# Gelu's results kept in the up product's bank, and the second late group routed earlier

**Trace summary.** One profiled execution on the slowest core, in us unless ns is written; L12 is line 12 of the kernel. 1 busy time (PEld: TensorE's weight loads), 2 busy tenths in 40 slices (PEclk: granted clock), 3 DMA queues, 4 the chain that ended last, 5 costly groups with the idle time before them and its releaser, 6 DMA issues. The chain is left out here.

```text
span 1132.2 us, 27394 instructions
## 1 busy us (share of the span) xinstructions
PE 1022.2 (90%) x7294; PEld 781.3 (69%) x7294; DVE 895.9 (79%) x2757; ACT 964.7 (85%) x3517; POOL 786.2 (69%) x1197
## 2 busy tenths in 40 slices
PE   5899999999999999999999999999899888889700
PEld 2588888888888888888888888888654444467500
DVE  5778888889998889888888888886768756657637
ACT  6899999999999999999999999997798768677424
POOL 6665578877788877777777777777356775556644
PEclk9999999999999999999999999999999989989955
DMA  4410000100000100000000000000433322220148
GB/s 150 125 42 13 14 17 25 37 25 23 24 23 27 35 15 13 16 16 16 15 16 16 14 16 15 16 15 18 127 111 97 100 91 64 71 69 25 37 175 281
DMA packets 53849, 57.91 MB, mean 51 GB/s; under 512 B 8108, under 2 KB 42783, under 8 KB 53700
## 3 DMA queue, kind: packets, MB, share of 16 engines
q1 hardware_dynamic: 36612, 35.11, 10.3%
q0 software_dynamic: 8640, 16.87, 4.5%
q10 hardware_dynamic: 8448, 4.20, 1.3%
HBM read 33.08 MB, written 23.97 MB: 50 GB/s over the span
## 5 line engine op out<-in xcount | busy, mean ns | idle before, releaser
L753 ACT ACTIVATE squares<-unit 128x128 f32<-128x128 f32 x1024 | 274.4, 305 | 3.8 <-PE unit L1225 3.5
L565 POOL TENSOR_TENSOR roped<-roped,rope_b 128x512 f32<-128x512 f32 x132 | 175.3, 1329 | 91.7 <-DVE rope_b L1085 87.9
L753 ACT ACTIVATION_READ_ACCUMULATOR squares<-unit 128x1 f32 x1024 | 236.4, 237 | 0.0
L1567 POOL DMA_INDIRECT y_rows<-y_out,place_y x142 | 150.7, 1061 | 94.4 <-DVE y_out L1989 50.5
L1085 DVE TENSOR_TENSOR rope_b<-unit,sin_sb 128x512 f32<-128x512 f32 x256 | 174.4, 681 | 14.7 <-ACT squares L753 12.4
L731 ACT ACTIVATE probs<-scores,rr 128x256 f32<-128x256 f32 x256 | 124.8, 488 | 42.6 <-issue 29.1
L1046 DVE SCALAR_TENSOR_TENSOR acc<-pv,den,acc 128x128 f32<-128x128 f32 x448 | 146.0, 340 | 0.3
L1975 DVE TENSOR_TENSOR hid_lo<-hidden,hid_hi 128x512 f16<-128x512 f32 (+1 forms) x144 | 92.3, 684 | 66.5 <-ACT hid_hi L1675 41.8
L1312 PEld LDWEIGHTS unit<-ident_wr,roped 128*128 128x128 f32 x1024 | 117.9, 141 | 31.9 <-ACT k_t L770 13.3
L1312 PE MATMUL unit<-ident_wr,roped 128*128 128x128 f32 x1024 | 135.4, 275 | 1.3 <-POOL roped L565 1.2
L574 POOL TENSOR_TENSOR roped<-roped,rr 128x1024 f32<-128x1024 f32 x64 | 121.6, 1901 | 12.7 <-DVE roped L1120 11.9
(11 more groups left out here) (304 smaller groups left out, 3069.4 us busy)
## 6 DMA issues: line engine op xcount, KB each, us to landing
shared<-y_rows SPq DMA_DIRECT2D x16, 512.0 KB, 5.7
x_all<-in_L_attn_x SPq DMA_DIRECT2D x32, 128.0 KB, 2.1
h_late<-in_L_ffn_W SPq DMA_DIRECT2D x16, 256.0 KB
out_x<-hidden ACTq DMA_DIRECT2D x16, 256.0 KB, 3.9
rope_b<-x_rows SPq DMA_DIRECT2D x13, 258.0 KB
tile_x<-x_rows SPq DMA_DIRECT2D x12, 258.0 KB
y_rows<-y_out,place_y POOLq DMA_INDIRECT x142
ga_b<-mod_dram SPq DMA_DIRECT2D x32, 64.0 KB
```

Source lines behind the costliest of these rows:

```text
L565: pool.tensor_tensor(out=roped[parity][:, u, heads], in0=roped[parity][:, u, heads], in1=rope_b[:, u % 2, heads], op=ALU.add)\
L753: nc.scalar.activation(squares[:, c * D:(c + 1) * D], UN[0][:, c * D:(c + 1) * D], ACT.Square, accum_out=ssq[parity][:, u * H + c:u * H + ...
L1567: pool.indirect_dma_start(out=y_rows, out_offset=bass.IndirectOffsetOnAxis(ap=place_y[i % (2 * SLOTS)][:, s:s + 1], axis=0), in_=y_out[at] ...
```

**Starting point.**

| what | before |
|---|---|
| time, median of 3 | 1137.75 us (1136.29 to 1140.17) |
| the profiled execution | 1134.02 us, span 1132.2 us |
| PE, ACT, DVE, POOL busy, share of the span | 90%, 85%, 79%, 69% |
| PE, ACT, DVE, POOL busy from 840 to 870 us, of 30 us | 28.57, 26.42, 23.03, 19.26 |
| the same from 900 to 930 us | 25.86, 21.26, 19.30, 21.64 |
| granted TensorE clock in these two stretches | 1.00, 0.89 |

**Task.**

```python
h = _layernorm(x) * (1 + ca) + sa
x = x + ga * attention(h)                       # 8 heads of 128, rmsnorm and rope on q and k, causal
h = _layernorm(x) * (1 + cb) + sb
# the feed-forward layer: E = 8 experts, K = 2 of them for a token, DFF = 512
scores = softmax(h @ Wr + br); _, top_idx = top_k(scores, K)
weights = softmax(where(mask > 0, scores, -inf))
hid = gelu(einsum('btc,ecd->bted', h, W1) + b1, approximate=False)
expert_out = einsum('bted,edc->btec', hid, W2) + b2
x = x + gb * einsum('bte,btec->btc', weights, expert_out)
```

**Patch.** Gelu writes its result back over the up product in the same PSUM bank. The f16 copy and the subtraction read it there, and the up product of the next body waits for the subtraction. The f32 tiles `hidden` go; a smaller tile, `totals`, holds the sums at the end. The second late group is turned in body 1 into another bank (`YR`), its normalisation goes from ScalarE to VectorE, and its further steps come in bodies 2 to 6. Its eight row scatters go out two in each of bodies 5 to 8, without the waits that spaced GpSimd's stores; the counts and the table of the remaining tiles are made in bodies 6 to 9 in place of 9 to 12.

```diff
-        LATE_AT = {n: (n - 8,) for n in range(8, 14)} | {14: (6, 7)}
+        LATE_AT = {n: (2 * n - 10, 2 * n - 9) for n in range(5, 9)}
-        hidden = [sb(f"hidden{k}", [P, FC, BIG]) for k in range(2)]
+        totals = sb("totals", [P, 4, BIG])
...
-                if n == 10:
+                if n == 7:
                     sp.wait_ge(S["table_step"], COUNT_STEPS)
...
                     for s in range(width(i) // P):
-                        if second and s == 1:
-                            wait(pool, "x_hi_done", n + 3)
-                        elif second and s == 2:
-                            wait(pool, "gelu_done", FC * (n + 1) + 2)
-                        elif second and s == 3:
-                            wait(pool, "hid_hi_done", 2 * (n + 1) + 1)
                         pool.indirect_dma_start(
...
                         pool.wait_ge(S["late_place"], 8)
-                        wait(pool, "hid_hi_done", 2 * (n + 1) + 2)
                         for k in LATE_AT[n]:
                             late_scatter(LG * K + k)
...
                 if n == 3:
-                    late_h2()
-                elif n == 5:
+                    late_rows(1)
+                elif n == 4:
                     late_exp(1)
-                elif n == 6:
-                    late_rows(1)
...
                         wait(act, "up_done", FC * n + k + 1)
-                        if k == 0:
-                            wait(act, "hid_split", FC * (n - 1))
                         for one, cols in mine:
-                            nc.scalar.activation(hidden[parity][:, k, cols],
-                                                 UP[k // 2][:, (k % 2) * 512 + cols.start:(k % 2) * 512 + cols.stop],
-                                                 ACT.Gelu, bias=b_t[:, bass.ds(one * FC + k, 1)], scale=1.0 / WS)\
+                            of = UP[k // 2][:, (k % 2) * 512 + cols.start:(k % 2) * 512 + cols.stop]
+                            nc.scalar.activation(of, of, ACT.Gelu, bias=b_t[:, bass.ds(one * FC + k, 1)], scale=1.0 / WS)\
                                 .then_inc(S["gelu_done"], 1)
...
-                        nc.scalar.activation(hid_hi[n % RING][:, pair, 0:width(n)], hidden[parity][:, pair, 0:width(n)],
+                        nc.scalar.activation(hid_hi[n % RING][:, pair, 0:width(n)],
+                                             UP[k][:, :].rearrange("p (m t) -> p m t", t=512)[:, :, 0:width(n)],
                                              ACT.Copy).then_inc(S["hid_hi_done"], 1)
...
+            def late_h2():
+
+                dve.wait_ge(S["late_turned"], 1)
+                for k in range(2):
+                    b = NB - 2 + k
+                    nc.vector.tensor_scalar(h2_late[:, LATE - 2 + k, :], YR[:, k * T:(k + 1) * T], mod_t[:, 3, b:b + 1],
+                                            mod_t[:, 2, b:b + 1], ALU.mult, ALU.add).then_inc(S["late_h2"], 1)
...
                         for m in range(pair.start, pair.stop):
-                            nc.vector.tensor_tensor(out=hid_lo[n % RING][:, m, 0:width(n)], in0=hidden[parity][:, m, 0:width(n)],
+                            of = UP[k][:, (m % 2) * 512:(m % 2) * 512 + width(n)]
+                            nc.vector.tensor_tensor(out=hid_lo[n % RING][:, m, 0:width(n)], in0=of,
                                                     in1=hid_hi[n % RING][:, m, 0:width(n)], op=ALU.subtract)\
...
-                        wait(pe, "gelu_done", FC * parts_to(n - 1) + len(parts(n - 1)) * (k + 1) if n else 0)
+                        wait(pe, "hid_split", FC * (n - 1) + k + 1 if n else 0)
...
                 if n == 1:
                     late_prefix(0)
+                    late_turn()
                 elif n == 2:
-                    late_turn()
-                elif n == 3:
                     late_logits(1)
+                    late_back(1)
                 elif n == 5:
-                    late_back(1)
-                elif n == 8:
                     late_prefix(1)
```

More of the change, by code:

```diff
@@ L1422, in adaln_block @@
         gated = [sb(f"gated{k}", [P, GT, M]) for k in range(2)]
-        sums = [hidden[0][:, k, :].rearrange("p (g m) -> p g m", m=M) for k in range(CS)]
+        sums = [totals[:, k, :].rearrange("p (g m) -> p g m", m=M) for k in range(CS)]
         XT = [ps(f"xt{k}", [P, 512]) for k in range(1)]
@@ L1598, in late_roots @@
                 nc.scalar.activation(guess_l[:, :], ln_l[:, :], ACT.Exp, scale=-0.5).then_inc(S["late_guess"], 1)
[L1600 to L1607, removed]
             def late_exp(q):
@@ L1618, in late_rows @@
                 for k in range(2):
-                    turned = (DN, RB)[q][:, k * T:(k + 1) * T].rearrange("p (j t m) -> p j t m", j=1, t=TT)
+                    turned = (DN, YR)[q][:, k * T:(k + 1) * T].rearrange("p (j t m) -> p j t m", j=1, t=TT)
                     nc.scalar.activation(rows_l[:, 2 * q + k, :, :, 0:M], turned.to_broadcast([P, K, TT, M]),
@@ L1921, in body @@
                     late_places(0)
[L1922 to L1927, removed]
+                elif n == 5:
                     late_which(1)
                     late_choice(1)
-                elif n == 9:
+                elif n == 6:
                     late_places(1)
                     all_counts()
-                elif n == 10:
+                elif n == 7:
                     all_ends()
-                elif n == 11:
+                elif n == 8:
                     all_steps()
-                elif n == 12:
+                elif n == 9:
                     all_experts()
@@ L1967, in body @@
                     late_choice(0)
+                    late_normal()
                 elif n == 1:
-                    late_normal()
+                    late_h2()
+                elif n == 2:
+                    late_top(1)
+                elif n == 4:
+                    late_score(1)
+                    late_best(1)
                 if UPW:
@@ L2032, in late_turn @@
                 pe.wait_ge(S["late_xn"], 2 * TT)
-                pe.wait_ge(S["late_place"], 1)
                 for k in range(2 * TT):
-                    ins = nc.tensor.transpose(RB[:, k * P:(k + 1) * P], xn_l[:, k, :], ident[:, :])
+                    ins = nc.tensor.transpose(YR[:, k * P:(k + 1) * P], xn_l[:, k, :], ident[:, :])
                 ins.then_inc(S["late_turned"], 1)
@@ L2041, in late_logits @@
                     pe.wait_ge(S["late_h2"], 2)
+                    pe.wait_ge(S["late_place"], 1)
                 dst = RB[:, 0:LG * E]
@@ L2051, in late_back @@
             def late_back(q):
-                if q == 1:
-                    pe.wait_ge(S["late_less"], 2)
                 for k in range(2 * TT):
-                    ins = nc.tensor.transpose((DN, RB)[q][:, k * P:(k + 1) * P],
+                    ins = nc.tensor.transpose((DN, YR)[q][:, k * P:(k + 1) * P],
                                               h2_late[:, 2 * q + k // TT, k % TT * P:(k % TT + 1) * P], ident[:, :])
@@ L2060, in late_prefix @@
             def late_prefix(q):
-                if q == 1:
-                    pe.wait_ge(S["late_rows"], LATE)
+                pe.wait_ge(S["late_less"], q + 1)
                 pe.wait_ge(S["late_counts"], 2 * (q + 1))
@@ L2145, in body @@
                     wait(pe, "y_step", 2 * i)
+                    if n == 3:
+                        pe.wait_ge(S["late_rows"], LATE)
                     for s in range(width(i) // P):
```

**Estimate beforehand.** ScalarE and TensorE were taken as close to full in bodies of about 6.1 us. Saving 3 to 10 us on ScalarE against 4 to 8 us back gave net about -3 us on 1137.75: 1134 us, range 1120 to 1149.

**After the run.** The kernel now needs 1.7% more time.

The kernel after takes 1155.97 us (median of 9, 1149.18 to 1158.3) where the kernel before takes 1135.51 us (median of 10): a ratio of 1.0168, 95% interval 1.0141 to 1.0195. It is slower by 20 us. The profiled execution took 1153.78 us, span 1152.0 us.

The account below looks back on a forecast made before the run.

Parts of the forecast that it names:

- ScalarE's time shrinks by 3 to 10 us: Gelu writes and f16 copies using the PSUM bank: 3 us over 72 copies, perhaps 7 us over 184 Gelu writes.
- ScalarE stands still for reasons that the change does not touch: ScalarE in the bodies: 18.0 us of waits marked remote in front of Gelu alone, taken as unaffected by the change.
- the longer loop: Next body's up product waits for VectorE's f16 rest, ready after 3.8 us; about four stalled bodies give 4 to 8 us back.
- the routing moved into earlier bodies: Second late group moved from bodies 8 to 14 into 5 to 8; GpSimd ends no ScalarE or TensorE wait, counted nothing.
- The rival named: TensorE's extra stops come in most bodies, about 0.4 us in each of 36, giving about 1150 us; slower had 0.32.

**Why the prediction was wrong.**

The prediction was 1134 us, about 3 us faster; the kernel after takes 1155.97 us and is 1.7% slower.

**The main cause.** Each half of the change costs some 10 us, and the two add up: with Gelu's in-place form alone the kernel took 1147.2 us against 1135.6, with the early routing alone 1145.0 us. In the in-place form the up product waits for Gelu, f16 copy and subtraction in a row, in a stage where ScalarE is stopped again and again and where the first bodies have nothing to cover a wait. TensorE's waits for VectorE in front of an up product were 25.9 us with this half alone and 25.7 us with the whole change; the kernel before waited 9.4 us there, for Gelu. TensorE's granted clock was lower too (from 864 to 912 us 0.82 in place of 0.96). Of the early routing the cost is measured, but not which of its steps makes it.

**That ScalarE's time shrinks by 3 to 10 us: held.** Gelu of 512 columns took 668 ns in place of 696, of 256 columns 466 in place of 485, the f16 copy 1031 in place of 1064: 100 x 0.028 + 84 x 0.019 + 70 x 0.033 = 6.7 us. The Trainium skill, page "ScalarE: Activation LUTs", section "Step-by-step: what each stage is for", says that ScalarE writes to PSUM faster than to SBUF; the 28 ns of this trace agree. The time was not saved in the end: ScalarE's idle time in front of Gelus of 512 columns alone rose from 23.1 to 37.8 us.

**That ScalarE stands still for reasons that the change does not touch: wrong.** The reason is GpSimd's row scatters. With half of the scatters of expert rows left out of the kernel before, ScalarE's waits marked remote, for which the profile names no engine, went from 34.6 us to none and the kernel from 1137.2 to 1084.5 us. The change moves scatters, and the stops change with them: 36.1 us in all, hardly more than before, but the longest took 5.17 us and not 2.7. The length of a run of scatters does not explain this. The longest stops after came among 12 scatters with at most one gap of 1.3 us, but the kernel before had unbroken runs of 13 and 12 scatters too.

**That the longer loop costs 1 to 2 us in about four bodies, 4 to 8 us in all: the mechanism was right, the size was not.** TensorE's waits in front of an up product rose by 16.3 us, from 7 waits to 13. In a steady body the loop does fit, as forecast: with half of the scatters TensorE has next to no gap from tile 13 to 36 in the kernels before and after, which need 140.2 and 139.6 us. But it does not fit in the first two bodies, which have no down product to fill TensorE's time. There TensorE waits 2.12 us for the rest even with VectorE's routing steps moved out of the way, and 3.93 us in the kernel after. And where ScalarE is stopped TensorE waits for Gelu, copy and subtraction in a row, up to 8.6 us and not 1 to 2. The longer wait alone, in the kernel before, cost 5.9 us; the in-place form with it 11.6 us, where the forecast had a net gain of 3.

**That the routing moved into earlier bodies counts for nothing: wrong.** Alone it cost 9.4 us. That GpSimd ends no wait of ScalarE or TensorE in the rows was no reason: its scatters stand behind the waits marked remote. In the profile with the early routing alone the start, from the first tile to the fifth, took 7 us longer: TensorE ran at half clock behind a wait of 3.23 us for VectorE (the kernel before waited 2.90 us there and kept its clock), and ScalarE stopped for 3.43 us. The next eight tiles took 14 us longer, under runs of 12 scatters; the last 23 took 17 us less, where no late scatters fall any more. The scatters carry their cost with them: put back into bodies 8 to 14 with the old spacing, they left the whole change at 1157.2 us, the cost now in the later bodies. That kernel, which is the in-place form with only the other routing steps early, is 10 us above the in-place form alone (1147.2 us). So the cost lies with those steps and not with the scatters' new places. VectorE's order in the first three bodies does not explain it (1155.9 us with its routing steps behind the rest); which step does is open.

**How it was to come out slower.** The rival named, a stop of TensorE of 0.4 us in each of 36 bodies and 1150 us, had the right engine and sign. But the stops were not spread evenly: up to the 13th tile the change loses 31.7 us, and behind it it gains 11.7. With half of the scatters 13.6 of the 20 us remain, nearly all of it in the first twelve tiles.

Still open: how a scatter of GpSimd holds up ScalarE. In the kernel after, what ScalarE waited for longest was work of TensorE that the trace shows as done, such as the four transposes at 863.99 us behind a copy that started at 869.73. The Trainium skill, page "Perfetto Trace Analysis", section "Summary: the profiler window per engine type", says that TensorE's end is an estimate and that the way of a semaphore's signal is not in the profile; so no row here shows whether the end or the signal was late. Open too is whether spacing the scatters in their new place helps (with the old waits put back there, 1148.1 us, with an interval that overlaps that of the change, and still runs of up to 10 scatters), and why the in-place form costs more than its wait, if it does.

**What to carry to other kernels.**

A wait that fits in a steady body has to be checked in the first bodies too, where the pipeline has nothing else to run, and in a body where an engine of the loop is stopped; there its whole length shows on TensorE, and TensorE's clock can fall behind it. When an engine stands still in front of data that are ready, look at what another engine does all through the stop before calling the stop a given: here leaving out half of GpSimd's scatters of expert rows took 52.7 us off the kernel before, more than twice what the change lost. Work moved to other bodies takes its collisions along: idle time of the engine that issues it does not make it free.

**What the runs showed of the hardware that was not expected.**

GpSimd's indirect DMAs hold up ScalarE, though what ScalarE waits for is TensorE's work. With half of the scatters of expert rows left out of the kernel before, ScalarE's waits marked remote went from 34.6 us to none. VectorE is held up too: its evacuation of turned rows waited 15.2 us marked remote in the kernel before, and not at all with half of the scatters. One scatter took about 0.98 us with 0.30 us to the next, and the DMA share was only 0.10 to 0.16 in the kernel before from 900 to 920 us.

What sets the length of a stop is not shown. The longest, 6.92 us, came in a run of 12 scatters, but a run of 13 in the kernel before came with stops of at most 2.15 us. The first late group's seven scatters passed without a stop in the kernel before (820 to 830 us) and came with one of 3.41 us in the kernel after (825 to 833 us). Runs of four came with stops too, as one of 4.12 us up to 1008.09 us in the kernel after with VectorE's routing steps moved.

TensorE's clock did not follow from the length of a wait alone. Behind a wait of 2.90 us in front of the same transposes the granted clock from 816 to 820 us was 1.00 in the kernel before and 0.62 in the same kernel with half of the scatters, where products of 0.38 us took 0.63.
